# Outputs queued later, eight value tiles, and gathers issued set by set in a four-stage residual kernel

## The chip, the cores and the metric

The kernel runs on one core of a Trainium2 chip. The metric is the device time of one execution in microseconds; lower is better. Three runs of the kernel before gave 448.71, 450.39 and 457.47 us, median 450.39 us. The profile is of one more execution of 449.91 us.

## The reference, cut to what matters

`x` is 128 items (B) by 32 rows (T) by 256 columns (D), in fp32. Four residual steps follow one another:

```python
x = x + einsum('bct,bcd->bdt', x, w0[cond])            # L0: a 32x32 mix per item
x = x + attention(x)                                    # L1
x = x + einsum('bct,bcd->bdt', x, w2[subj])             # L2
x = x + einsum('bct,bcd->bdt', x, w3[subj]) + bias[subj]  # L3
```

L1 takes each item's 32 rows as tokens. It projects them to 8 query heads and 4 key and value heads of 32, normalises (RMS) and rotates queries and keys, writes the new keys and values into a paged cache (blocks of 16 positions, found through a table of 257 blocks per item), and attends over a window of the last 128 positions:

```python
k_all = k_blocks[block_tables]; v_all = v_blocks[block_tables]
scores = einsum('bghtd,bgsd->bghts', q, k_all) * 256**-0.5
p = softmax(where(allowed, scores, -inf)); o = einsum('bghts,bgsd->bghtd', p, v_all)
x = x + o @ Wo.T
```

## The kernel before, in words

**Tiling.** The 128 items are taken four at a time: 32 groups `n` (NT), whose 4 x 32 tokens fill the 128 partitions. A group has two halves of heads `u = 2n, 2n+1` (NU = 64 units) and two *sets* of cache rows `w = 2n, 2n+1` (NW = 64 sets), each of two items. "A pair" in this text is the two sets of one group, and two steps of the second stage.

**First stage** (about the first 145 us): L0, the projections, norms and rotations, group by group (`a_slot`), and the new keys and values scattered to `fresh` in DRAM (line 373). In its last part GpSimd already gathers the old rows of sets 0 to 7.

**Second stage** (the rest): one step `j` for each unit. Around the change the work of a set goes like this:

1. `old_rows(w)` (line 344): GpSimd gathers 88 rows of 4 KB from the cache into slot `w % 8` of `win`. It waits until set `w - 8`, which had the slot, was moved by the sync queue (`s_vals`) and its keys were transposed by TensorE (`s_kt`).
2. `new_rows(w)` (line 351): GpSimd gathers over them the rows that this call has itself written to `fresh`. It waits for the landing of `old_rows(w)`.
3. `keys(w)` (line 840): TensorE transposes the keys in step `j = w - 4`.
4. `values(W)` of the sync queue (line 300): four DMAs of 48 KB carry the value half of the slot, interleaved, to a value tile `vals`. They wait for the new rows and for TensorE's products of set `W - VRING` (`s_pv`), which had the tile.
5. `values(n)` of TensorE (line 875): probabilities times values for both sets of group `n`, in step `j = 2n + 2`.
6. TensorE projects (891) and mixes L2 and L3 as one product with a 128 x 128 matrix (897) in step `2n + 3`; ScalarE adds the bias into `x4[n % 2]` (742), in step `2n + 4`; the sync queue stores it (309). GpSimd spreads that matrix out of `mix` (336, `expand`); it waits until the mix of group `n - 2` is over (`s_l2`).

**What sets the order.** Every engine runs its instructions in program order, and nothing is scheduled by a tool: the order is the loops' own. The sync queue issues the moves of sets W = 0, 1, 2, ... and behind those of each odd set W one output, n = (W - 5) / 2, which waits for `x4` of that group. GpSimd's loop is over groups: the new rows of two sets, the old rows of the next two, one `expand`. `x4` has two buffers, so ScalarE's line 742 for group n waits for the output of group n - 2.

Of the kernel before, what the change touches and what calls it, by code (L numbers as in the profile page):

```python
# [22 lines left out]
NT = B // TB  # L23
# [17 lines left out]
NU = GSZ * NT  # L41
NW = 2 * NT
RING = 8
VRING = 4
SRING = 3
KRING = 8

# [28 lines left out]
def wait(eng, sem, value):  # L76
    if value > 0:
        eng.wait_ge(sem, value)


def build(nc, x, choices, spread_choices, tables, bias, w0, w2, w2t, w3, wqkv, wo, q_scale, k_scale,
# [3 lines left out]
    with ctx:  # L85
        def sb(name, shape, dt=F32):
            return ctx.enter_context(nc.sbuf_tensor(name, shape, dt))

        def sem(name):
            return ctx.enter_context(nc.semaphore(name))  # L90
# [7 lines left out]
        mix = sb("mix", [P, NT, T])  # L98
# [58 lines left out]
        def cut(n):  # L157
            a = work[:, at[0]:at[0] + n]
            at[0] += n
            assert at[0] <= WORK, at[0]  # L160
            return a
# [21 lines left out]
        kt = [cut(2 * KEYS).rearrange("p (o e k) -> p o e k", o=RUN, e=2) for _ in range(4)]  # L183
        vals = [cut(4 * P).rearrange("p (e c k) -> p e c k", e=2, c=2) for _ in range(VRING)]
        pts = cut(4 * 2 * G * P).rearrange("p (n h k) -> p n h k", n=2, h=GSZ)
        ot = [cut(GSZ * P).rearrange("p (h b t) -> p h b t", h=GSZ, b=TB) for _ in range(2)]
        wbd2 = [cut(P) for _ in range(2)]
# [57 lines left out]
        s_win = [sem(f"new_rows_loaded{k}") for k in range(RING)]  # L245
        s_vals = [sem(f"values_moved{k}") for k in range(VRING)]
        s_kt, s_kc = sem("keys_transposed"), sem("keys_ready")
        s_s, s_max, s_e, s_pt, s_pc, s_pv = (sem(n) for n in (
            "scores", "maxima", "probs", "probs_transposed", "probs_t_ready", "pv_done"))
        s_rl, s_rs, s_rbc, s_ot, s_wo, s_w23 = (sem(n) for n in (  # L250
            "sum_recips", "recips_spread", "recips_copied", "o_normed", "wo_done", "mix23_ready"))
        s_x2, s_l2, s_x4 = (sem(n) for n in ("x2_ready", "mix23_done", "x4_ready"))
# [16 lines left out]
        @block.sync  # L269
        def _(sp):  # L270
            sp.dma_start(smalli[:, 0:3], choices).then_inc(s_cho, 16)
            sp.dma_start(kvt_i, spread_choices).then_inc(s_spc, 16)
            for k, w in enumerate((w2, w2t, w3)):
                sp.dma_start(wsubj[:, k], w.rearrange("s c d -> c s d")).then_inc(s_wsubj, 16)
            sp.dma_start(xall[:, 0:NT // 4, :], xv[:, 0:NT // 4, :]).then_inc(s_x[0], 16)
            sp.wait_ge(s_mixg[0], 16)
            sp.dma_start(d_w[0], xmix[:, :]).then_inc(s_mixd[0], 16)
            sp.wait_ge(s_mixd[0], 16)
            sp.dma_start(wc[:, :, :], mixv[0]).then_inc(s_mix[0], 16)
            sp.wait_ge(s_w23s, 1)  # L280
            sp.dma_start(d_w23.rearrange("s (c d) -> c s d", c=T), wsubj[:, 3]).then_inc(s_w23d, 16)

            for k in range(2):
                sp.wait_ge(s_itemg[k], 16)
                sp.dma_start(newv[2 * k], items[:, k]).then_inc(s_items, 16)
            sp.dma_start(xall[:, NT // 4:NT // 2, :], xv[:, NT // 4:NT // 2, :]).then_inc(s_x[1], 16)
            sp.dma_start(xall[:, NT // 2:NT, :], xv[:, NT // 2:NT, :]).then_inc(s_x[2], 16)

            sp.wait_ge(s_mixg[1], 16)
            sp.dma_start(d_w[1], xmix[:, :]).then_inc(s_mixd[1], 16)  # L290
            sp.wait_ge(s_mixd[1], 16)
            sp.dma_start(mix[:, :, :], mixv[1]).then_inc(s_mix[1], 16)

            def values(W):
                r, m = W % RING, W % VRING
                sp.wait_ge(s_win[r], 16 * (W // RING + 1))
                wait(sp, s_pv, W - VRING + 1)
                for e in range(2):
                    for o in range(2):
                        sp.dma_start(vals[m][WR * o:WR * (o + 1), e], win[WQ * e:WQ * e + WR, r, o:RUN:2, P:2 * P]).then_inc(s_vals[m], 16)  # L300

            sp.wait_ge(s_qtc, NT)
            for W in range(NW + 4):
                if W < NW:
                    values(W)
                n = (W - 5) // 2
                if W % 2 == 1 and n >= 0:
                    sp.wait_ge(s_x4, n + 1)
                    sp.dma_start(outv[n], x4[n % 2]).then_inc(s_out[n % 2], 16)
            for k in range(2):  # L310
                sp.wait_ge(s_out[k], 16 * (NT // 2))

        @block.gpsimd
        def _(pool):
# [20 lines left out]
            def expand(dst, src, sm):  # L335
                nc.gpsimd.tensor_tensor(dst.rearrange("p (b d) -> p b d", b=TB),  # L336
                                        src.unsqueeze(1).broadcast_to([P, TB, T]),
                                        bmask.unsqueeze(2).broadcast_to([P, TB, T]), ALU.mult).then_inc(sm, 1)

            def old_rows(w):  # L340
                r = w % RING
                wait(pool, s_vals[(w - RING) % VRING], 64 * ((w - RING) // VRING + 1))
                wait(pool, s_kt, w - RING + 1)
                pool.indirect_dma_start(out=win[0:WP, r].rearrange("p o e -> p (o e)"), out_offset=None, in_=partv[0],  # L344
                                        in_offset=bass.IndirectOffsetOnAxis(ap=widx[0:WP, 0, w:w + 1], axis=0),
                                        bounds_check=NCACHE * PARTS - 1, oob_is_err=False).then_inc(s_old[r], 16)

            def new_rows(w):
                r = w % RING
                pool.wait_ge(s_old[r], 16 * (w // RING + 1))  # L350
                pool.indirect_dma_start(out=win[0:WP, r].rearrange("p o e -> p (o e)"), out_offset=None, in_=partv[1],  # L351
                                        in_offset=bass.IndirectOffsetOnAxis(ap=widx[0:WP, 1, w:w + 1], axis=0),
                                        bounds_check=B * NI * PARTS - 1, oob_is_err=False).then_inc(s_win[r], 16)
# [47 lines left out]
                new_rows(w)  # L401
            pool.wait_ge(s_mix[1], 16)
            pool.wait_ge(s_qtc, NT)
            for n in range(NT):
                w = RING + 2 * n
                for k in (w - 2, w - 1):
                    if RING <= k < NW:
                        new_rows(k)
                for k in (w, w + 1):
                    if k < NW:  # L410
                        old_rows(k)
                wait(pool, s_l2, n - 1)
                expand(wbd2[n % 2], mix[:, n, :], s_w23)

        @block.vector
        def _(dve):
# [328 lines left out]
        def _(pe):  # L745
# [117 lines left out]
            def values(n):  # L863
# [3 lines left out]
                for k in range(2):  # L867
                    W = 2 * n + k
                    pe.wait_ge(s_vals[W % VRING], 64 * (W // VRING + 1))
                    for e in range(2):  # L870
# [91 lines left out]
```

## Time and profile before

| | |
|---|---|
| median of three runs | 450.39 us (448.71 to 457.47) |
| profiled execution | 449.91 us, its span 448.1 us |
| TensorE matmul busy | 365.5 us (82%), 6026 instructions |
| VectorE, ScalarE, GpSimd busy | 285.8 us (64%), 248.1 us (55%), 208.7 us (47%) |
| mean granted TensorE clock | 0.929 of full |
| DMA | 63.44 MB, mean 142 GB/s; gathers' queue 27.4%, sync and ScalarE queue 24.1% of 16 engines |

The span is from the first to the last instruction. 1.8 us of the execution lie outside it. In the profile's strip of 40 slices (11.2 us each) the second stage begins in slice 13. Busy shares are means over both stages; a share says nothing by itself of what an engine waits for. For that the waits, the chain of waits and the timelines are read, whose rows stand below. "Idle before, releaser" is the time an engine stood still before an instruction and what ended it. A DMA that an engine issues is short on that engine (about 1 us on GpSimd) and lands some us later.

### The profile page before, as it was taken

How to read it: one execution, taken by the hardware profiler on the slowest of the kernel's cores; microseconds unless marked ns; L12 is line 12 of the kernel's file. 1: busy time of each engine (PE TensorE's matmuls, PEld its weight loads, DVE VectorE, ACT ScalarE, POOL GpSimd, SP SyncE). 2: the span in 40 equal slices, each digit the busy share in tenths (PEclk: the TensorE clock that was granted, in tenths of full speed). 3: DMA queues.
4: the chain of work that ended last, by engine and by line, in shares of the span. 5: the costliest groups of instructions: out<-in, count | busy, mean ns of one | idle time of the engine just before them, and what ended most of it. 6: DMA issues, size and time to landing. Idle time of an engine off the chain costs nothing.

```text
span 448.1 us, 15974 instructions
## 1 busy us (share of the span) xinstructions
PE 365.5 (82%) x6026; PEld 244.9 (55%) x6026; DVE 285.8 (64%) x1021; ACT 248.1 (55%) x912; POOL 208.7 (47%) x239
## 2 busy tenths in 40 slices
PE   1409799999979698889887979679869897889885
PEld 0205466666644375666565656456647675656663
DVE  4880999889992275647474656655664573755772
ACT  3854477776652564744464745665563744655561
POOL 3204556458735544445355454644554455544200
PEclk9999999999999798989698989998996996988997
DMA  7999715112211855655756646675565655665430
GB/s 233 413 346 357 236 39 158 41 37 77 79 59 55 175 119 135 146 134 124 125 135 142 156 113 135 155 156 135 131 145 141 141 131 125 142 150 137 101 80 26
DMA packets 71068, 63.44 MB, mean 142 GB/s; under 512 B 28283, under 2 KB 63147, under 8 KB 70480
## 3 DMA queue, kind: packets, MB, share of 16 engines
q0 software_dynamic: 20608, 31.64, 27.4%
q1 hardware_dynamic: 47600, 27.43, 24.1%
q10 hardware_dynamic: 2784, 3.35, 2.3%
q8 instruction: 49, 0.80, 0.8%
q14 instruction: 27, 0.22, 0.2%
HBM read 58.02 MB, written 15.76 MB: 165 GB/s over the span
## 4 chain that ended last, share of the span: by engine, by line
DMA 36%; PE 15%; issue 11%; POOL 5%; DVE 1%; POOLq 0%; ACT 0%; DVEq 0%
DMA win<-cache,widx 27%; DMA win<-fresh,widx 9%; POOL win L351 4%; PE banks L859 4%; PE banks L891 3%; PE banks L875 3%; PE banks L840 2%; PE banks L850 2%; PE banks L884 1%; DVE work L628 1%; POOL win L344 1%; DMA fresh<-work,toki 1%; PE banks L897 0%; POOLq L351 0%; POOLq L344 0%
## 5 line engine op out<-in xcount | busy, mean ns | idle before, releaser
L351 POOL DMA_INDIRECT win<-fresh,widx x64 | 67.6, 1056 | 116.1 <-DMA win<-cache,widx 101.5
L722 ACT ACTIVATE work<-work 128x176 f32<-128x176 f32 x256 | 109.4, 431 | 0.7 <-DVE work L597 0.6
L628 DVE COPY work<-banks 96x1024 f32<-96x1024 f32 x64 | 78.1, 1221 | 37.7 <-PE banks L859 37.1
L714 ACT COPY work<-banks 128x352 f32<-128x352 f32 x64 | 28.7, 449 | 115.4 <-PE banks L840 115.2
L597 DVE CUSTOM_DVE_ANT_0 work<-banks,masks 128x176 f32<-128x176 f32 x256 | 71.4, 334 | 15.6 <-PE banks L850 15.0
L344 POOL DMA_INDIRECT win<-cache,widx x64 | 67.2, 1049 | 26.1 <-issue 21.0
L859 PE MATMUL banks<-cst,work 128*96 128x128 f32 x512 | 78.3, 303 | 0.0
L859 PEld LDWEIGHTS banks<-cst,work 128*96 128x96 f32 x512 | 61.7, 139 | 4.6 <-issue 1.4
L840 PE MATMUL banks<-cst,win 88*128 88x88 f32 x256 | 33.4, 255 | 37.7 <-DMA win<-fresh,widx 37.1
L811 PE MATMUL banks<-wqkv_sb,work 128*128 128x512 f32 x128 | 60.8, 598 | 0.0
L840 PEld LDWEIGHTS banks<-cst,win 88*128 88x128 f32 x256 | 23.8, 147 | 56.1 <-issue 54.5
L722 ACT ACTIVATION_READ_ACCUMULATOR work<-work 128x1 f32 x256 | 48.5, 189 | 0.0
L618 DVE TENSOR_TENSOR work<-banks,work 128x256 f32<-128x256 f32 x32 | 13.6, 425 | 54.3 <-issue 48.6
L875 PE MATMUL banks<-work 96*32 96x64 f32 x2048 | 40.4, 234 | 6.4 <-issue 4.1
L373 POOL DMA_INDIRECT fresh<-work,toki x32 | 34.2, 1069 | 19.5 <-DVE work L585 11.7
L850 PE MATMUL banks<-work,qt 32*32 32x176 f32 x2048 | 41.4, 356 | 1.9 <-ACT work L714 1.1
L891 PE MATMUL banks<-wo_sb,work 128*128 128x256 f32 x128 | 41.1, 448 | 0.7 <-DVE work L618 0.7
L875 PEld LDWEIGHTS banks<-work 96*32 96x32 f32 x2048 | 34.0, 118 | 11.6 <-issue 5.4
L796 PE MATMUL banks<-xall,work 128*128 128x256 f32 x64 | 20.6, 409 | 15.4 <-POOL work L336 15.4
L891 PEld LDWEIGHTS banks<-wo_sb,work 128*128 128x128 f32 x128 | 25.2, 219 | 14.3 <-issue 11.8
L811 PEld LDWEIGHTS banks<-wqkv_sb,work 128*128 128x128 f32 x128 | 22.2, 194 | 15.6 <-issue 15.6
L742 ACT ACTIVATE work<-banks,biast 128x256 f32<-128x256 f32 x32 | 15.2, 475 | 24.6 <-PE banks L897 24.6
(136 smaller groups left out, 507.7 us busy)
## 6 DMA issues: line engine op xcount, KB each, us to landing
work<-win SPq DMA_DIRECT2D x256, 48.0 KB
fresh<-win SPq DMA_DIRECT2D x2, 2048.0 KB, 9.4
out<-work SPq DMA_DIRECT2D x32, 128.0 KB
xall<-x SPq DMA_DIRECT2D x2, 1024.0 KB, 14.0
fresh<-work ACTq DMA_DIRECT2D x1, 2048.0 KB, 27.6
xall<-x SPq DMA_DIRECT2D x1, 2048.0 KB, 19.7
d_w<-xmix SPq DMA_DIRECT2D x2, 512.0 KB, 4.4
win<-cache,widx POOLq DMA_INDIRECT x64, 5.4
```

Source lines behind the costliest of these rows:

```text
L344: pool.indirect_dma_start(out=win[0:WP, r].rearrange("p o e -> p (o e)"), out_offset=None, in_=partv[0], in_offset=bass.IndirectOffsetOnAx ...
L351: pool.indirect_dma_start(out=win[0:WP, r].rearrange("p o e -> p (o e)"), out_offset=None, in_=partv[1], in_offset=bass.IndirectOffsetOnAx ...
L373: pool.indirect_dma_start(out=rowv, out_offset=bass.IndirectOffsetOnAxis(ap=toki[:, k:k + 1], axis=0), in_=kvr[r], in_offset=None, bounds_ ...
L597: ins = v.tensor_tensor_reduce(runs(prob[u % SRING][:, g], WR), runs(ps[g][:, 0:KEYS], WQ), runs(masks[:, u // GSZ], WQ), 1.0, MASKED * 25 ...
L628: v.tensor_copy(pts[0:PR, (j // GSZ) % 2, j % GSZ].rearrange("p (r k) -> p r k", r=2), pspt[0:PR]).then_inc(s_pc, 1)
L722: e = a.activation(p, p, ACT.Exp, bias=nmax[u % SRING][:, g:g + 1], scale=-1.0, accum_out=rsum[n % 2][:, G * h + g:G * h + g + 1])
L811: last = mm(psq[k % 4][:, :], x1t[k % 2][:, d], wqkv_sb[:, d, :], start=(d == 0), stop=(d == 1))
L840: last = nc.tensor.transpose(psm[:, WP * o:WP * (o + 1)], win[0:WP, w % RING, o, 0:P], ident[0:WP, 0:WP])
L850: last = mm(ps[g][T * b:T * (b + 1), 0:KEYS], qt[r, n, b, h], kt[(2 * n + b // 2) % 4][r, :, b % 2], start=True, stop=True)
L859: last = nc.tensor.transpose(pspt[0:PR, q // 4, P * (q % 4):P * (q % 4 + 1)], prob[u % SRING][:, g, PR * c:PR * (c + 1)], ident)
L875: last = mm(pso[HD * g:HD * (g + 1), 2 * T * b:2 * T * (b + 1)], vals[W % VRING][0:PR, e, c, HD * g:HD * (g + 1)], pts[0:PR, n % 2, :, fir ...
L891: last = mm(psm[:, 0:D], ot[n % 2][:, h].rearrange("p b t -> p (b t)"), wo_sb[:, h, :], start=(h == 0), stop=(h == 1))
```

## The change

Three edits, all in the second stage:

- `VRING` goes from 4 to 8: eight value tiles, so the moves of set W wait for the products of set W - 8, not W - 4. (`s_vals` becomes eight semaphores, and `old_rows(w)` waits for the one of slot `w % 8`.)
- The output of group n stands behind the moves of set 2n + 9 in the sync queue, before behind those of set 2n + 5.
- GpSimd's loop is over sets: old rows of set w, then new rows of set w - 3; behind each odd set one `expand`.

```diff
-VRING = 4
+VRING = 8
+BEHIND = 3
+AFTER = 9
...
-            for W in range(NW + 4):
+            for W in range(NW + AFTER - 1):
                 if W < NW:
                     values(W)
-                n = (W - 5) // 2
+                n = (W - AFTER) // 2
                 if W % 2 == 1 and n >= 0:
                     sp.wait_ge(s_x4, n + 1)
                     sp.dma_start(outv[n], x4[n % 2]).then_inc(s_out[n % 2], 16)
...
-            for n in range(NT):
-                w = RING + 2 * n
-                for k in (w - 2, w - 1):
-                    if RING <= k < NW:
-                        new_rows(k)
-                for k in (w, w + 1):
-                    if k < NW:
-                        old_rows(k)
-                wait(pool, s_l2, n - 1)
-                expand(wbd2[n % 2], mix[:, n, :], s_w23)
+            for w in range(RING, NW + RING):
+                if w < NW:
+                    old_rows(w)
+                if RING <= w - BEHIND < NW:
+                    new_rows(w - BEHIND)
+                n = (w - RING) // 2
+                if (w - RING) % 2 == 1:
+                    wait(pool, s_l2, n - 1)
+                    expand(wbd2[n % 2], mix[:, n, :], s_w23)
```

On GpSimd, in the middle of the second stage, one turn of the loop of the kernel before reads so (`win<-fresh` are new rows, `win<-cache` old rows; the number behind `old_rows_loaded` is the slot of the ring):

```order
L351 DMA win<-fresh,widx 88x1024 [waits old_rows_loaded4]
L351 DMA win<-fresh,widx 88x1024 [waits old_rows_loaded5]
L344 DMA win<-cache,widx 88x1024 [waits keys_transposed,values_moved2]
L344 DMA win<-cache,widx 88x1024 [waits keys_transposed,values_moved3]
L336 TENSOR_TENSOR work<-mix,cst 128x128 [waits mix23_done]
L351 DMA win<-fresh,widx 88x1024 [waits old_rows_loaded6]
L351 DMA win<-fresh,widx 88x1024 [waits old_rows_loaded7]
```

and of the changed kernel so (lines are two further down):

```order
L346 DMA win<-cache,widx 88x1024 [waits keys_transposed,values_moved6]
L353 DMA win<-fresh,widx 88x1024 [waits old_rows_loaded3]
L346 DMA win<-cache,widx 88x1024 [waits keys_transposed,values_moved7]
L353 DMA win<-fresh,widx 88x1024 [waits old_rows_loaded4]
L338 TENSOR_TENSOR work<-mix,cst 128x128 [waits mix23_done]
L346 DMA win<-cache,widx 88x1024 [waits keys_transposed,values_moved0]
L353 DMA win<-fresh,widx 88x1024 [waits old_rows_loaded5]
```

The new rows that wait for slot 6 stood, before, right behind the old rows of slots 6 and 7 and the `expand`; now three sets' old rows and three sets' new rows stand between a set's old rows and its new rows.

On the sync queue the second stage began like this (`work<-win` are the moves, 4 for each set; `out<-work` an output):

```order
L292 DMA mix<-d_w 128x32x32
L300 DMA work<-win 48x2x128 x24
L309 DMA out<-work 128x256
L300 DMA work<-win 48x2x128 x8
L309 DMA out<-work 128x256
```

and begins like this now:

```order
L294 DMA mix<-d_w 128x32x32
L302 DMA work<-win 48x2x128 x40
L311 DMA out<-work 128x256
L302 DMA work<-win 48x2x128 x8
L311 DMA out<-work 128x256
```

The first output moved from behind the moves of 6 sets to behind those of 10; from there on each pair has 8 moves and one output, as before.

## Rows read from the trace of the kernel before

**Rows 1.** Page: the chain that ended last, shares of the span by line

```profile
DMA win<-cache,widx 27%; DMA win<-fresh,widx 9%; POOL win L351 4%; PE banks L859 4%; PE banks L891 3%; PE banks L875 3%; PE banks L840 2%; PE banks L850 2%; PE banks L884 1%; DVE work L628 1%; POOL win L344 1%; DMA fresh<-work,toki 1%; PE banks L897 0%; POOLq L351 0%; POOLq L344 0%
```

**Rows 2.** Waits, 160 to 448 us: engine line waited for: us, times, longest

```profile
POOL win L351 <- DMA win<-cache,widx: 101.5, 29, 6.6
...
PE banks L840 <- DMA win<-fresh,widx: 34.7, 22, 3.1
PE banks L875 <- issue: 4.1, 4, 2.1
```

**Rows 3.** Timeline of GpSimd: start, length, line, tiles, idle time before and releaser

```profile
277.60 1.06 POOL L351 DMA_INDIRECT win<-fresh,widx  x1 [4.91 <-DMA win<-cache,widx]
278.96 1.05 POOL L351 DMA_INDIRECT win<-fresh,widx  x1 [0.30 <-PE banks L840]
280.32 1.04 POOL L344 DMA_INDIRECT win<-cache,widx  x1 [0.30 <-issue]
...
282.74 0.41 POOL L336 TENSOR_TENSOR work<-mix,cst 128x128 f32<-128x128 f32 x1
285.47 1.06 POOL L351 DMA_INDIRECT win<-fresh,widx  x1 [2.32 <-DMA win<-cache,widx]
```

**Rows 4.** Timeline of TensorE, one late set of keys

```profile
300.52 0.49 PE L840 MATMUL banks<-cst,win 88*128 88x88 f32 x4 [2.60 <-DMA win<-fresh,widx]
...
306.72 0.50 PE L840 MATMUL banks<-cst,win 88*128 88x88 f32 x4
```

**Rows 5.** Timeline of TensorE, a pair of sets without a wait

```profile
344.12 0.49 PE L840 MATMUL banks<-cst,win 88*128 88x88 f32 x4
...
346.54 0.50 PE L840 MATMUL banks<-cst,win 88*128 88x88 f32 x4
...
351.21 0.50 PE L840 MATMUL banks<-cst,win 88*128 88x88 f32 x4
```

**Rows 6.** PE PEld DVE ACT POOL busy us by stretch, granted clock, DMA share, GB/s

```profile
344.12:351.21 7.09, 6.99 (x177) 5.08 (x175) 5.48 (x22) 4.95 (x20) 3.41 (x4) 1.00 0.54 132
302.10:305.50 3.40, 3.40 (x42) 2.32 (x42) 1.75 (x3) 1.10 (x6) 1.16 (x2) 0.50 0.35 94
159.50:424.90 265.40, 225.81 (x5048) 162.25 (x5045) 160.18 (x610) 144.65 (x579) 129.00 (x141) 0.90 0.59 136
```

**Rows 7.** Timeline of TensorE, key transposes of set 8 and set 63

```profile
168.87 0.49 PE L840 MATMUL banks<-cst,win 88*128 88x88 f32 x4
...
424.90 0.49 PE L840 MATMUL banks<-cst,win 88*128 88x88 f32 x4
```

**Rows 8.** Sync queue: two rows of its timeline, then ns min/median/max of one issue

```profile
146.98 21.14 SPq L300 DMA_DIRECT2D work<-win  x24
...
284.17 6.25 SPq L300 DMA_DIRECT2D work<-win  x8
...
L300 SPq DMA_DIRECT2D work<-win x240: 582/600/1822, 163.0 to 433.8; - x120
...
L309 SPq DMA_DIRECT2D out<-work x32: 332/349/1651, 168.8 to 445.9; - x32
```

**Rows 9.** Gathers of line 344, then of line 351: issue to landing

```profile
DMA to landing us min/median/max: 4.3/5.4/6.9
...
DMA to landing us min/median/max: 5.6/6.0/9.4
```

**Rows 10.** Timeline of GpSimd at the start of the second stage

```profile
160.46 1.05 POOL L344 DMA_INDIRECT win<-cache,widx  x1 [3.21 <-DMA work<-win]
...
163.35 1.06 POOL L351 DMA_INDIRECT win<-fresh,widx  x1 [1.39 <-DMA win<-cache,widx]
```

**Rows 11.** Waits of the sync queue, whole program

```profile
SPq L78 <- PE banks L875: 59.1, 30, 5.5
SPq L309 <- ACT work L742: 37.1, 21, 5.9
...
SPq L311 <- DMA out<-work: 1.4, 1, 1.4
```

## The prediction, made before the changed kernel ran

> **What bounds the kernel now.** I read the views in this order: the chain of waits, the waits of each engine in the second stage, the timelines around the longest ones, then the busy times by stretch.
>
> The chain that ended last spends 27% of the span in gathers of old rows and 9% in gathers of new rows [rows 1]; no engine's own work has more than 4%. The waits say where: GpSimd stands 101.5 us before gathers of new rows, because the old rows of the same set have not landed, and TensorE stands 34.7 us before key transposes, because the new rows have not [rows 2]. The timeline of GpSimd shows the loop that makes it so [rows 3]: old rows issued at 280.32, nothing to do after the expand at 282.74, 2.32 us of standing until they land, new rows only at 285.47. The cycle closes on itself: the next old rows stand behind the new rows, and the new rows behind the landing of the old. Two turns of new rows, 277.60 and 285.47, are 7.9 us apart; others are longer.
>
> TensorE pays twice. At 300.52 it has waited 2.60 us, and the step that follows takes 306.72 - 300.52 = 6.20 us [rows 4] where the same step without a wait ahead of it takes 351.21 - 346.54 = 4.67 us [rows 5]. [...]
>
> A pair of sets that waits for nothing takes 351.21 - 344.12 = 7.09 us [rows 5], and TensorE's matmuls are busy for 6.99 of it at the full clock [rows 6]: without late gathers TensorE is the bound. From the transposes of set 8 to those of set 63 the kernel needs 424.90 - 168.87 = 256.0 us [rows 7] for 27.5 pairs, 9.31 us each.
>
> **What the change does, part by part.**
>
> *TensorE's stretch from set 8 to set 63.* 27 pairs of 7.09 and a last step of 4.67 us are 196.1 us; against 256.0 us that is **-59.9 us**, if no gather is late. [...]
>
> *Does GpSimd keep up?* Of its own work a pair needs four gathers 1.36 us apart (277.60 to 278.96) and an expand of 0.41 us with a gap of 0.3, 6.1 us [rows 3]. That is under 7.09. The order now puts three sets between old and new rows of one set, at least 3 x 1.36 x 2 = 8 us; old rows land in 5.4 us, 6.9 at most [rows 9]. So the 101.5 us go.
>
> *The ring of eight slots.* This is what is late next. New rows of set w land; its values are moved; the old rows of set w + 8 go out; three sets later, and one gather further, its new rows; they land. That is 8 steps of T us per set, of which 3 T are the distance of three sets, so 5 T = move + 0.3 + 1.36 + landing of new rows. The trace has no landing of a move by itself, so it is bounded. From below: a set's four moves take 4 x 0.60 + gaps = 2.5 us to issue [rows 8] and the last output of the program, on idle DMA engines, lands 1.4 us after its issue [rows 11]: 3.9 us. From above: in the burst at the start the moves of set 1 begin some 2.7 us after 146.98 [rows 8] and release GpSimd at 160.46 [rows 10]: 10.5 us. I take 7, the middle, since the DMA engines are busy 0.59 of the loop [rows 6], which lies between. New rows land in 6.0 us, bounds 5.6 and 9.4 [rows 9]. 5 T = 7 + 0.3 + 1.4 + 6.0 = 14.7, 5.9 us for a pair: under 7.09, so **0**. By the upper ends it is 10.5 + 0.3 + 1.4 + 9.4 = 21.6, 8.6 us for a pair, and the ring decides.
>
> *Eight value tiles.* The sync queue waited 59.1 us for TensorE's products (line 78) [rows 11], hidden behind the gathers. The moves of set W waited for products in step W - 2; now these are four steps earlier, behind the landing of the set itself. Without it the cure of GpSimd's order would stop here. Worth 0 by itself, and necessary for the term above.
>
> *The output moved.* It passes the moves of four more sets on the sync queue: 16 moves. It waited 37.1 us for ScalarE [rows 11] and held back the moves behind it; four sets later `x4` is ready. The new danger is ScalarE, which reuses `x4` for group n + 2 in step 2n + 8, while the output of group n leaves behind the moves of set 2n + 9, whose keys TensorE transposes in step 2n + 5. From there to the reuse are some 8.4 us (a pair, the rest of a step); the moves take 2.5, the issue 0.35 [rows 8], the landing lies between 1.4 and 8 (the upper end of the move without its issue): 7.5 us with the middle. Hidden; by the upper end it shows 2.4 us, and only where the set has landed no earlier than TensorE asks for it.
>
> *The sync queue's own work:* 8 moves in 6.25 us in a row with a long issue among them, 0.35 us for the output [rows 8]: 6.6, under 7.09. **0**.
>
> *Expand's wait.* Each expand now holds two gathers of old and two of new rows behind it. The mix of group n - 2 is over at least two pairs before the transposes of set 2n + 8, so 14.18 - 2.42 = 11.8 us before those of set 2n + 7, whose new rows are the second gather behind the expand: 0.3 + 0.4 + 0.3 + 1.4 + 6.0 = 8.4 us. Hidden with 3.4 us to spare; at a landing of 9.4 just so.
>
> *The start.* The first new rows of the loop (set 8) went out at 163.35 [rows 10], behind the old rows of sets 8 and 9; now they are behind those of 8 to 11, which need the moves of set 3. Four sets' moves take 4 x 2.6 from 146.98, and land up to 8 us later: 165.4, new rows at 167 and landed at 173, against 168.87 for the transposes: at most +4. Sooner moves help the sets behind. I take **+3**.
>
> *Stalls that are no wait.* Line 875 on TensorE has 4.1 us in four stalls with no releaser [rows 2], each of which can bring a spell at half clock. The change does not touch them, and the 7.09 us do not have them: **+3**.
>
> Before set 8 and behind set 63 nothing changes. Sum, against the profiled execution: 449.9 - 59.9 + 3 + 3 = **396 us**. The median of the runs, 450.39, is 0.5 us above it, too little to correct for.
>
> **The rivals.**
>
> *A, the DMA engines stretch the landings, and the ring of eight slots decides.* The same bytes go in 200 instead of 256 us: 0.59 x 265.4 us of DMA work in about 207 us is a share of 0.76. For it: at the start, where moves and gathers are in flight together, a set's move took up to 10.5 us; the moves of 4 more sets are now early, and new rows go out while old ones are still under way. Against: the share stays under 1, and the stretch 344.12 to 351.21 has 0.54 without a late set. [...] From the rows: half way between my values and the upper ends 5 T is 18.2, a pair 7.3; at the upper ends 8.6. The time is 27.5 x (7.3 to 8.6) in place of 27.5 x 7.09: +5 to +42 us, with the spells at half clock inside, 401 to 438. As its middle I take 8.0: 421 us.
>
> *B, the wait only changes its name.* GpSimd would stand before old rows for the moves as it stood before new rows for the old. Then a pair stays near 9.3, 442 to 459 us. For it: 59.1 and 37.1 us of waits on the sync queue. Against: exactly these two are taken away by the same change. Landings would have to go past every upper end.
>
> *C, slower: the sync queue becomes the bound.* Place: line 302, the issue of a move. Its median is 0.60 us but single ones take up to 1.82 [rows 8]. If two queues in flight make long issues the rule, the queue sets the pace: at a mean of 1.2 us a pair takes 8 x 1.2 + 0.6 = 10.2 us, 27.5 x (10.2 - 9.31) = +24 us, 474 us. It makes the kernel slower by over 2% from a mean issue of 1.13 us on. Against: the set of eight at 284.17 took 6.25 us with one long issue among them.
>
> **How the numbers follow.** Forecast, TensorE is the bound, 388 to 400 us: 0.62. A, 401 to 438: 0.27. B: 0.07. C and the like: 0.04. The predicted time is the likeliest case, 396 us. The lower end of the range is the sum without the two surcharges and with 2 us for the bound's own scatter: 388. The upper end takes in half of A: 420, which leaves out about 0.2. Within 2% means 441 to 459 us, about what a measurement here can tell from no change: faster 0.89, within 0.07, slower 0.04.
>
> **What would show it.** Right: GpSimd's waits for `win<-cache` nearly gone and in their place waits at the expand; pairs of transposes 7.1 us apart; clock near 1.0 in the second stage; DMA share near 0.75; TensorE's matmuls in the chain of waits instead of gathers. Wrong: TensorE still waits for new rows every pair (A), GpSimd waits for moves at old rows (A, B), issues of moves above 0.8 us in the mean (C), or ScalarE stands before line 742 for an output. What makes the number wrong at most is the landing of a move, the one term without a row of its own.

## The result, and the profile after

The changed kernel took 425.25 us (median of 4 runs, 422.7 to 428.37), the kernel before on the same chips 453.93 us. The ratio is 0.946 with a 95% interval of 0.934 to 0.958: 5.4% faster. 396 us was forecast, with a range up to 420. Times in this text are medians of all runs of a kernel; a ratio and its interval leave out the slow ones, over 1.5% above the fastest of the same kernel, so it can differ from the ratio of the medians. The profiled execution took 424.11 us, its span is 422.3 us.

The page of the changed kernel, line by line against the page before:

```profile
span 422.3 us, 15970 instructions
...
PE 357.4 (85%) x6026; PEld 237.9 (56%) x6026; DVE 284.1 (67%) x1021; ACT 246.4 (58%) x912; POOL 207.3 (49%) x239
...
PEclk9999999999999968899989989999999969999999
...
PE 53%; issue 6%; DMA 5%; SPq 2%; DVE 1%; POOL 1%; ACT 0%; POOLq 0%; DVEq 0%
```

Gathers had 36% of the chain of waits before [rows 1]; all DMA together has 5% now, and TensorE 53%, before 15%. (That TensorE had no more than 4% before is so of its single lines only.) The waits of the second stage (engine line waited for: us in total, times, longest) answer to [rows 2]:

```profile
POOL work L338 <- PE banks L898: 76.8, 29, 6.7
POOL win L353 <- issue: 16.3, 53, 0.4
PE banks L876 <- issue: 9.8, 8, 2.5
PE banks L851 <- issue: 4.4, 5, 1.4
PE banks L841 <- DMA win<-fresh,widx: 3.2, 1, 3.2
PE banks L892 <- issue: 1.5, 1, 1.5
```

GpSimd's 101.5 us before new rows are gone. Its free time stands at the expand now, 76.8 us, where it costs nothing. TensorE waits once for new rows, 3.2 us at set 8, and not again in 55 steps. But "issue", time in which nothing that the profile shows was waited for, went from 4.1 us to 15.7 us. One such stall in TensorE's timeline (start, us, engine line op tiles, idle before and releaser):

```profile
213.96 0.49 PE L841 MATMUL banks<-cst,win 88*128 88x88 f32 x4
214.39 1.25 PE L876 MATMUL banks<-work 96*32 96x64 f32 x61
217.84 0.30 PE L876 MATMUL banks<-work 96*32 96x64 f32 x3 [2.20 <-issue]
218.07 1.08 PE L860 MATMUL banks<-cst,work 128*96 128x128 f32 x8
219.08 0.89 PE L851 MATMUL banks<-work,qt 32*32 32x176 f32 x32
219.89 2.07 PE L892 MATMUL banks<-wo_sb,work 128*128 128x256 f32 x4
...
222.71 0.52 PE L841 MATMUL banks<-cst,win 88*128 88x88 f32 x4
```

TensorE stops for 2.20 us in the middle of a run of 64 like products, at no wait of the program, and this step takes 8.75 us in place of 4.67. The stretches (busy us and instructions of PE, PEld, DVE, ACT, POOL; granted clock, DMA share, GB/s) show the second half of the price, then a step without such a stall, then the whole from set 8 to set 63:

```profile
219.20:222.50 3.30, 3.30 (x48) 1.90 (x51) 1.70 (x3) 0.00 (x0) 0.21 (x1) 0.51 0.84 190
181.44:186.78 5.34, 5.30 (x129) 3.78 (x129) 3.47 (x14) 3.64 (x17) 4.09 (x4) 1.00 0.73 163
172.80:400.30 227.50, 209.29 (x4826) 148.54 (x4827) 149.94 (x572) 135.63 (x549) 119.70 (x132) 0.96 0.64 153
```

After the stall the granted clock is 0.51 of full from 219.20 to 222.50. The stretch from set 8 (172.82) to set 63 (400.32) takes 227.5 us, before 256.0 [rows 7]; of 27.5 clean pairs it would be 196.1. Where this excess of 31.4 us lies can be told step by step: from the transposes of an odd set to those of the next even one it takes 2.41 to 2.44 us, as in the clean pair of [rows 5]; all of the excess is in the steps from an even set to an odd one, which hold the values (line 876), the densest instructions of TensorE in the timeline above: 61 of them in 1.25 us, where line 851 has 32 in 0.89.

The excess has three parts. The 13 stalls of over 0.3 us are 15.3 us. The granted clock is 0.50 of full in five spells of 3.4 us, one behind the wait of set 8, the other four at the stalls of 2.20, 1.62 and 2.52 us, two in a row at the last. Before, the step of 6.20 us [rows 4] that had one such spell in it [rows 6] was 1.53 us longer than the clean one of 4.67 [rows 5]; at this price the five are some 7.7 us, an estimate. Some 8 us are left, without any idle time of TensorE over 0.3 us: the step from 181.44 takes 5.34 us, not 4.67, at the full clock. What makes such steps longer no run here shows.

### The profile page after: what moved, and what is told of

It is laid out like the page before. It is cut to its first block, busy times and chain, and to the rows that moved or that the text cites. A ratio compares the mean times of both kernels' runs of the same rounds, so it can differ in the third digit from the quotient of the medians.

```text
span 422.3 us, 15970 instructions
## 1 busy us (share of the span) xinstructions
PE 357.4 (85%) x6026; PEld 237.9 (56%) x6026; DVE 284.1 (67%) x1021; ACT 246.4 (58%) x912; POOL 207.3 (49%) x239
## 4 chain that ended last, share of the span: by engine, by line
PE 53%; issue 6%; DMA 5%; SPq 2%; DVE 1%; POOL 1%; ACT 0%; POOLq 0%; DVEq 0%
PE banks L860 14%; PE banks L876 9%; PE banks L892 8%; PE banks L851 8%; PE banks L841 6%; PE banks L885 4%; PE banks L898 3%; DMA win<-fresh,widx 3%; SPq L302 2%; DMA work<-win 2%; DVE work L629 1%; DMA fresh<-work,toki 1%; POOL win L346 0%; POOL fresh L375 0%; DVE work L567 0%
## 5 line engine op out<-in xcount | busy, mean ns | idle before, releaser
L353 POOL DMA_INDIRECT win<-fresh,widx x64 | 66.4, 1038 | 22.2 <-issue 21.2
L860 PE MATMUL banks<-cst,work 128*96 128x128 f32 x512 | 71.2, 284 | 0.0
L860 PEld LDWEIGHTS banks<-cst,work 128*96 128x96 f32 x512 | 56.5, 131 | 3.7 <-issue 0.6
L876 PE MATMUL banks<-work 96*32 96x64 f32 x2048 | 42.0, 223 | 12.1 <-issue 9.8
L338 POOL TENSOR_TENSOR work<-mix,cst 128x128 f32<-128x128 f32 x32 | 12.5, 392 | 76.9 <-PE banks L898 76.8
L892 PE MATMUL banks<-wo_sb,work 128*128 128x256 f32 x128 | 38.9, 428 | 2.2 <-issue 1.5
L892 PEld LDWEIGHTS banks<-wo_sb,work 128*128 128x128 f32 x128 | 23.2, 201 | 14.0 <-issue 12.0
L812 PEld LDWEIGHTS banks<-wqkv_sb,work 128*128 128x128 f32 x128 | 22.0, 192 | 15.3 <-issue 15.3
```

The costliest lines, as they stand in the source:

```text
L812: last = mm(psq[k % 4][:, :], x1t[k % 2][:, d], wqkv_sb[:, d, :], start=(d == 0), stop=(d == 1))
L860: last = nc.tensor.transpose(pspt[0:PR, q // 4, P * (q % 4):P * (q % 4 + 1)], prob[u % SRING][:, g, PR * c:PR * (c + 1)], ident)
L876: last = mm(pso[HD * g:HD * (g + 1), 2 * T * b:2 * T * (b + 1)], vals[W % VRING][0:PR, e, c, HD * g:HD * (g + 1)], pts[0:PR, n % 2, :, fir ...
L892: last = mm(psm[:, 0:D], ot[n % 2][:, h].rearrange("p b t -> p (b t)"), wo_sb[:, h, :], start=(h == 0), stop=(h == 1))
```

## The experiments

**What a stall is.** DMA queue q8, which the page calls "instruction", has 49 transfers of 16,384 bytes in either kernel (page before and after, part 3), 0.80 MB; TensorE has 12,533 records in the trace, which is 256 to a transfer. In the kernels with the merged products, below, it is 46 transfers and 11,765 records, 256 again. From these counts I take q8 to bring TensorE its instructions in blocks of 256. I counted the records of TensorE up to the end of each stall over 0.3 us between sets 8 and 63, key transposes left out, and took the remainder by 256:

```
kernel   stalls  remainder at the end of each            transfer's end to stall's end, us
before      4    194 193 193 193                          1.44 1.94 1.06 1.37
after      13    194 193 193 193 194 194 194 193          1.25 to 1.61 in all 13
                 194 194 194 193 193
```

Every stall ends at the same place of a block of 256 instructions, its border, and 1.06 to 1.94 us after a 16 KB transfer has ended, in the changed kernel some 1.4 us. So I take a stall to be a late block. (Why the remainder is 193 or 194 and not 0 the trace does not show; instructions ahead of the first record would make it so.) I take the border to which transfer i belongs to be one block ahead, and the time at which TensorE crosses the border before it as the time of its request. Both are assumptions: in the kernel before 3 of 40 transfers begin up to 1.24 us sooner than that. Counted so, the transfer begins 1.45 us later in the kernel before (median) and 1.87 us later in the changed one, at most 5.0; it takes 1.2 us, and 1.4 us more pass. From one border to the next TensorE takes 4.5 us at the fastest in the changed kernel, so a transfer that begins over 1.9 us late can make it stop, by an estimate from these figures. Counted one by one: in neither kernel did a stall follow a transfer that began less than 1.98 us after its border. Of the 39 transfers of the changed kernel 19 began later than that, and 13 of them brought a stall; of the 40 of the kernel before 11 did, and 4 of them brought one. So a single transfer that began some 2 us late was enough for a stall.

**Theory T**, a guess at the cause: moves and gathers stand ahead of TensorE's blocks on the DMA engines, and dense stretches meet the late ones. **Rival R1:** TensorE outruns its blocks whatever the traffic. Besides, the parts of the change were put to the test. Expectations stand as they were on record before each run.

**The parts of the change, each left out.** GpSimd's order alone:

```diff
-VRING = 8
+VRING = 4
-AFTER = 9
+AFTER = 5
```

> The changed kernel with four value tiles and the outputs where they were: GpSimd's order alone. The explanation so far (the order ends GpSimd's wait, the tiles and the outputs are needed with it): the moves of set 2n+4 wait for the products of group n in step 2n+2, and from there moves 2.5 + 4.1, old rows' issue 1.4 and landing of new rows 5.7 us lead to the transposes of set 2n+9 in step 2n+5: 14 us, and 2.8 us more to the products of group n+2, so 8.4 us for a pair, 9.2 with a spell at half clock in each: 435 to 450 us, TensorE waits for new rows again. Rival (the tiles and outputs are worth nothing, GpSimd's order is all of it): 420 to 428 us as in the changed kernel.

Measured 470.81 us, ratio to before 1.038 (1.029 to 1.047): slower than before. TensorE waits for new rows again, as expected, but the time lies 20 us above the range given.

```profile
POOL win L346 <- DMA work<-win: 111.6, 27, 6.4
PE banks L841 <- DMA win<-fresh,widx: 54.9, 26, 5.0
```

GpSimd waits for moves as long as it waited for old rows before, and TensorE waits 20 us more than before. New rows now stand behind the old rows of three later sets, whose slots are not free: an account from the waits, not tried by itself.

Tiles and outputs alone, GpSimd's loop of before:

> The changed kernel with GpSimd's loop of before (new rows, new rows, old rows, old rows, expand): eight tiles and late outputs alone. Explanation: GpSimd's own cycle through the landing of the old rows stays, 446 to 456 us, GpSimd's waits for win<-cache near 100 us. Rival (the sync queue's waits of 59 and 37 us held the gathers back): 430 us or less.

Measured 449.24 us, ratio 0.988 (0.978 to 0.998), in the range given, GpSimd's wait as expected:

```profile
POOL win L353 <- DMA win<-cache,widx: 98.3, 29, 5.8
```

Outputs where they were (`AFTER = 5`), the rest changed:

> The changed kernel with the outputs where they were, behind the moves of set 2n+5. Explanation: the moves of set 2n+6 wait behind x4 of group n (step 2n+4), and new rows of set 2n+11 are due in step 2n+7: 14.4 us to their landing and 2.4 us to the next but one x4, 8.4 us for a pair without spells at half clock: 432 to 448 us. Rival (the output's place does not matter): 420 to 428 us.

Measured 461.32 us, ratio 1.013 (1.005 to 1.021): 1.3% slower than before, above what I gave either theory. In its trace the sync queue waits 105.5 us for ScalarE at the output and GpSimd 100.5 us for moves. So the new order is a loss where the outputs stay early, with eight tiles (1.013) and more so with four (1.038), and the other two edits are worth 1% without the order. The order and the late outputs with four tiles were not run, so that the eight tiles are needed too is argued from the waits, not shown.

**Traffic.** The next three kernels leave out traffic, and with it the right data: from set 8 on TensorE works on other values. The moves of sets 8 to 63 small:

```diff
+                        if W < VRING:
                             sp.dma_start(vals[m][WR * o:WR * (o + 1), e], ...)
+                        else:
+                            sp.dma_start(vals[m][WR * o:WR * o + 16, e, 0:1, 0:16], win[WQ * e:WQ * e + 16, r, o:o + 1, P:P + 16])
```

> The changed kernel in which the moves of sets 8 to 63 carry only 16 partitions of 64 bytes (the values of later groups are then those of sets 0 to 7): same instructions, same waits, some 25 percent of 16 DMA engines' time less. Theory T: TensorE's stalls in the second stage are late blocks of its own instructions (16 KB, 256 instructions), late because moves and gathers are ahead of them on the DMA engines. T expects the 31 us above clean pairs to fall to under 12 us and the time to 398 to 408 us; the start of a block's transfer comes 1 us instead of 1.9 us (median) after the boundary is crossed. Rival R1: TensorE simply runs through dense stretches faster than blocks can come, whatever the traffic: 25 to 31 us stay, 418 to 426 us.

Measured 409.85 us, ratio 0.896 (0.886 to 0.906). The excess fell from 31.4 to 18.5 us: between the two theories. Small moves and small gathers:

```diff
-                pool.indirect_dma_start(out=win[0:WP, r]..., in_=partv[0], ...)
+                pool.indirect_dma_start(out=full if w < RING else full[:, 0:16], in_=partv[0] if w < RING else slim[0], ...)
```

> The small moves of before, and gathers of sets 8 to 63 that fetch 64 bytes a row in place of 4 KB (other rows of the cache, so the attention of those sets is over other data): same instructions and waits, hardly any DMA traffic in the second stage. Theory T (late blocks of TensorE's own instructions, held up by traffic): a block's transfer starts 0.9 us after the boundary is crossed as in the tail of the program, 2.6 us more bring it to TensorE, under the 4.5 us that 256 instructions need at the least: the 31 us above clean pairs fall to under 6 us, 392 to 400 us. Rival R1 (TensorE outruns its blocks whatever the traffic): the 18.5 us of the small moves stay, 405 to 412 us.

Measured 396.35 us, ratio 0.885 (0.877 to 0.892). Small gathers with full moves:

> The changed kernel with full moves and gathers of 64 bytes a row for sets 8 to 63 (the attention of those sets is over other data). T with the gathers as the larger part (their rows of 4 KB take 0.25 us each of a DMA engine): the excess over clean pairs falls from 31 to under 16 us, 400 to 410 us. If only the sum of both counts beyond a threshold it would be more: under 8 us, 394 to 400. If the moves are the larger part: over 20 us, 412 to 420.

Measured 398.74 us, ratio 0.887 (0.881 to 0.893). The stretches from 180 to 380 us of the changed kernel, then of the small moves, the small gathers and both, in this order:

```profile
180.00:380.00 200.00, 183.35 (x4230) 129.94 (x4232) 132.82 (x508) 120.08 (x487) 110.72 (x122) 0.97 0.66 156
```

```profile
180.00:380.00 200.00, 192.63 (x4525) 137.74 (x4524) 141.80 (x547) 128.47 (x520) 114.11 (x125) 0.99 0.44 114
```

```profile
180.00:380.00 200.00, 195.30 (x4789) 141.71 (x4774) 149.81 (x578) 136.10 (x553) 115.11 (x127) 1.00 0.33 77
```

```profile
180.00:380.00 200.00, 193.90 (x4742) 140.52 (x4744) 150.95 (x578) 134.69 (x544) 113.49 (x126) 1.00 0.11 25
```

| | changed | small moves | small gathers | both small |
|---|---|---|---|---|
| DMA share | 0.66 | 0.44 | 0.33 | 0.11 |
| excess over clean pairs, us | 31.4 | 18.5 | 9.0 | 6.8 |
| stalls over 0.3 us: number, sum in us | 13, 15.3 | 4, 3.6 | 3, 2.8 | 4, 3.0 |
| a block's transfer after its border, us, median and most | 1.87, 5.0 | 1.49, 4.2 | 0.91, 2.8 | 1.15, 3.4 |

The few stalls that are left end at the border too. So T holds for the stalls: with the same instructions and waits, either kind of traffic made small takes away three quarters of their time or more, and R1, which would have kept them, falls, but for the 3 us that are left with both small. In what way the traffic holds the blocks up, on the DMA engines or elsewhere, was not shown. The delay does not simply follow the share, as it is 1.15 us with both small and 0.91 with the gathers alone. For the whole excess T was too bold: 18.5 us where under 12 was expected, 6.8 where under 6, and 398.74 us for the small gathers lies below T's range and in that of the rival with a threshold, which also asked for an excess under 8 us, where it is 9.0.

The table shows one thing more. Small moves and small gathers leave the same few stalls, yet 18.5 and 9.0 us of excess. Less the stalls and the spells at a clock of 0.50 (9.3 us long in all with small moves, 3.4 with small gathers, none with both, at 1.53 us for 3.4 as above), some 8 us are left in the changed kernel, then 11, 5 and 4, estimates from one profile each. So the gathers, whose rows are 4 KB, seem to cost TensorE something besides late blocks, more than the moves, whose rows are 512 bytes. By what, no run here shows.

**When GpSimd gathers.** Behind its wait at the expand GpSimd issues four gathers in 5.1 us, and this is when TensorE comes to the values:

```profile
257.36 0.39 POOL L338 TENSOR_TENSOR work<-mix,cst 128x128 f32<-128x128 f32 x1 [0.89 <-PE banks L898]
258.22 1.07 POOL L346 DMA_INDIRECT win<-cache,widx  x1 [0.47 <-issue]
259.60 1.04 POOL L353 DMA_INDIRECT win<-fresh,widx  x1 [0.30 <-issue]
260.94 1.05 POOL L346 DMA_INDIRECT win<-cache,widx  x1 [0.31 <-issue]
262.30 1.03 POOL L353 DMA_INDIRECT win<-fresh,widx  x1 [0.30 <-issue]
265.17 0.39 POOL L338 TENSOR_TENSOR work<-mix,cst 128x128 f32<-128x128 f32 x1 [1.84 <-PE banks L898]
```

The expand one group later:

```diff
-                n = (w - RING) // 2
-                if (w - RING) % 2 == 1:
+                n = (w - RING) // 2 - 1
+                if (w - RING) % 2 == 1 and n >= 0:
```

> The changed kernel with the expand of each group, and its wait for the mix of two groups back, one group later in GpSimd's order. In the changed kernel GpSimd waits 77 us there, and then issues four gathers in a row, in the step in which TensorE is densest. T: gathers spread over both steps, fewer late blocks, the 31 us become 20 to 27: 413 to 422 us. Rival R2 (only the mean traffic counts, and it is the same): 422 to 428 us.

Measured 414.15 us, ratio 0.920 (0.913 to 0.928), excess 22.0 us, both in T's ranges. GpSimd's waits are spread, which paces it by both steps:

```profile
POOL win L346 <- PE banks L841: 32.0, 13, 4.5
POOL work L338 <- PE banks L898: 27.4, 5, 6.8
```

Both once more, side by side on one chip:

> The changed kernel once more, for a comparison on the same chip with the three below: 420 to 428 us. If the theory of late blocks holds, every stall of TensorE of more than 0.3 us between set 8 and set 63 ends at the same place of a block of 256 instructions again.

> The kernel with the expand one group later, again: T 410 to 418 us, 7 us or more under the changed kernel of this job. Rival (the first result was the chip's or the day's): no further than 3 us from it.

The changed kernel 427.18 us, ratio 0.930 (0.922 to 0.937); the expand later 418.60 us, 0.925 (0.920 to 0.930). The medians lie 8.6 us apart, but the ratios only 0.5%, some 2 us, with intervals that overlap. So this pair does not confirm the 7 us that T asked for; with the first ratios, 0.920 against 0.946, a gain is likely, not proven. The excess with the expand later was 20.8 us, its stalls 10.8 us. The changed kernel's stalls ended at the border again, 14 of 14. Two groups later:

> The expand two groups later than in the changed kernel. With the expand one group later GpSimd still waited 27 us there and already 32 us for key transposes and 17 us for moves. T: what counts is that gathers are spread over the steps; most of it is already so, 408 to 416 us, GpSimd's wait at the expand under 5 us. Rival R4 (GpSimd now runs right behind TensorE and the moves, so new rows come later and TensorE waits for them): over 418 us.

421.11 us, ratio 0.921 (0.913 to 0.928): by the ratio not to be told from one group later, excess 20.8 us. The median lies in R4's range, but R4's mechanism is not there: TensorE's waits show none for new rows. The wait at the expand did not fall under 5 us either; it stayed at 25.4 in four waits.

**TensorE's instructions.** 8 spreading products done as 2:

```diff
-                    for g in range(G):
-                        last = mm(psr[HD * g:HD * (g + 1), P * h:P * (h + 1)], rinv[n % 2][:, G * h + g:G * h + g + 1].broadcast_to([P, HD]), ident, ...)
+                    last = mm(psr[:, P * h:P * (h + 1)], rinv[n % 2][:, P * h:P * (h + 1)], ident, ...)
...
-                    v.reciprocal(rinv[n % 2], rsum[n % 2]).then_inc(s_rl, 1)
+                    v.reciprocal(rinv[n % 2].rearrange("p (k d) -> p k d", d=HD), rsum[n % 2].unsqueeze(2).broadcast_to([P, GSZ * G, HD])).then_inc(s_rl, 1)
```

> The changed kernel with the 8 products of line 885 that spread the reciprocals done as 2 (VectorE writes each reciprocal 32 times, 256 elements in place of 8): 24 TensorE instructions fewer in a pair out of some 390, three blocks fewer in all. T: 256 instructions reach further, the excess falls by a fifth: 412 to 422 us. Rival R3 (the stalls are a matter of the dense products 876 and 851 alone, and wider products cost TensorE what they save): 422 to 430 us.

428.34 us, ratio 0.955 (0.948 to 0.961): no gain, as R3 had it. Its groups and TensorE's waits say why: VectorE's reciprocal takes 1744 ns for 256 elements where it was 193 ns for 8, and TensorE stood 18.3 us before its transposes in 27 steps:

```profile
L625 DVE RECIPROCAL work<-work 128x256 f32<-128x256 f32 x9 | 15.7, 1744 | 0.0
```

```profile
PE banks L841 <- issue: 18.3, 27, 0.7
```

> The last two edits together. T: the gains add up, 408 to 418 us. R2 and R3: 422 to 430 us.

422.94 us, ratio 0.939 (0.933 to 0.946), with the same 0.7 us, in 24 steps; the gains did not add up. Then the reciprocal of 8 elements and a copy that writes them 32 times, and in odd steps TensorE's projection ahead of its scores:

```diff
+                n = (j - 3) // 2
+                if j % 2 == 1 and 0 <= n < NT:
+                    ...
+                    project(n)
                 if 0 <= j + 2 < NU:
                     scores(j + 2)
-                n = (j - 3) // 2
-                if j % 2 == 1 and 0 <= n < NT:
-                    ...
-                    project(n)
```

> The expand one group later, the reciprocals taken once (8 elements) and written 32 times by a copy of VectorE, the 8 spreading products done as 2, and TensorE's projection put ahead of its scores in odd steps. In the run with the merged products VectorE's reciprocal of 256 elements took 1.74 us and TensorE waited 0.7 us for it before the transposes of each odd step; both should go. T: 24 of some 390 instructions of a pair less, a clean pair of 6.95 to 7.1 us, the excess under that of the expand alone: 402 to 412 us. R3 (wider products cost what they save): 410 to 418 us as without.

405.65 us (before 454.22 in the same job). Which of its edits did it was open, so each ran alone, all with the expand later:

> The kernel with the expand later and the 2 merged products by way of a copy, TensorE's order kept. T (fewer instructions mean fewer and shorter stalls at block borders): 404 to 411 us, stalls of TensorE at borders under 7 us. Rival (the order of projection and scores was the gain): 413 to 419 us.

> The kernel with the expand later and TensorE's projection ahead of its scores in odd steps, products not merged: all 12,533 TensorE instructions. T: 411 to 419 us, stalls at borders near 10 us as with the expand alone. Rival (the order was the gain): 403 to 409 us.

> The expand later, the merged products by way of a copy and the projection first, together once more, for a comparison on the same chip: 402 to 408 us, and again under both of the two kernels that have one part each.

Merged with the order kept: 409.35 us, ratio 0.902 (0.895 to 0.908), in T's range, but its stalls are still 10.7 us where T asked for under 7, so T's reason for the gain is not borne out; the 18.3 us before the transposes are gone. Projection first, products as they were: **400.44 us, ratio 0.886 (0.878 to 0.893)**. Both: **399.09 us, 0.887 (0.882 to 0.893)**. I had expected the number of instructions to matter and the order not; the order is the larger gain, and with it the merged products add nothing that can be measured. A pair of the kernel with the projection first, then the start and the end of a step without a stall:

```profile
246.38 0.52 PE L841 MATMUL banks<-cst,win 88*128 88x88 f32 x4
...
248.83 0.50 PE L841 MATMUL banks<-cst,win 88*128 88x88 f32 x4
249.25 1.15 PE L876 MATMUL banks<-work 96*32 96x64 f32 x60
251.00 0.30 PE L876 MATMUL banks<-work 96*32 96x64 f32 x4 [0.59 <-issue]
251.23 1.08 PE L860 MATMUL banks<-cst,work 128*96 128x128 f32 x8
252.15 1.03 PE L892 MATMUL banks<-wo_sb,work 128*128 128x256 f32 x4
253.10 0.58 PE L851 MATMUL banks<-work,qt 32*32 32x176 f32 x32
...
254.21 0.53 PE L841 MATMUL banks<-cst,win 88*128 88x88 f32 x4
...
357.41 0.49 PE L841 MATMUL banks<-cst,win 88*128 88x88 f32 x4
...
361.84 0.52 PE L841 MATMUL banks<-cst,win 88*128 88x88 f32 x4
```

Between the 64 products of line 876 and the 32 of line 851 now stand, behind the 8 of line 860, the 4 long ones of line 892, which take 1.03 us for 8 instructions. Two things are different with it. A clean step is 4.43 us where it was 4.67, and the step between 2.44 where it was 2.41, some 5.7 us less over 27 pairs. And stalls over 0.3 us sum to 4.5 us (10.8 with the expand alone), with all 12,533 instructions: likely because the dense stretch is broken up. The two effects were not run apart.

## Why the prediction was wrong

Point by point, against the profiled execution:

- *GpSimd keeps up, the 101.5 us go:* right. The profile shows no wait for old rows before new rows worth a line.
- *The ring of eight slots, 5.9 us for a pair:* right that it does not decide. From the landing records of the changed kernel a set's moves take 2.8 us to issue and 4.1 us more to land, 7.1 us in all (medians; 7 us were taken for both), new rows 5.7 us (6.0 taken).
- *Eight tiles, the output, the sync queue, the expand's wait, each 0:* right as terms with all three edits together. That the order needs the tiles was said; that it needs the output's new place as well, and is a loss of 1.3% without it, was not.
- *The start, +3:* set 8 is transposed at 172.82 instead of 168.87, +3.95. Right.
- *The stretch from set 8 to set 63, -59.9, with +3 for stalls that are no wait:* **this is the step that failed.** "Stalls that are no wait ... the change does not touch them." It does. The stretch fell by 28.5 us where 59.9 were forecast; in place of the +3 stands an excess of 31.4. Of it 15.3 us are stalls, TensorE's late blocks, and about 6 the four spells at a clock of 0.50 that come with them; 1.5 are the spell behind the wait of set 8, and some 8 are steps that are longer without a stall, for which the prediction had no term and whose cause stays open. The change acts on the late blocks from two sides. More of them are late, 19 transfers in place of 11, with a DMA share in the stretch of 0.64 in place of 0.59. And more of the late ones show, 13 of 19 in place of 4 of 11: TensorE no longer pauses for gathers, which likely gave a block time to come. The sum with the measured term is 449.9 - 59.9 + 4.0 + 31.4 - 1.2 (a shorter end behind set 63) = 424.2 us, and 424.11 was measured.
- *Where it could have been seen:* the four stalls of [rows 2] were called stalls with no releaser and carried over as a constant. Counting instructions up to them gives the remainders 194, 193, 193, 193 by 256, in the trace of before.
- *Rival A, 421 us:* its number lies near the result, its mechanism did not happen. TensorE waited for no gather after set 8, and moves and gathers landed about as soon as taken. What bears on the case is a queue that the prediction did not name: q8, which I take to carry TensorE's instructions. Its transfers began 5.0 us late at most with full traffic and 2.8 with small gathers; how other traffic delays them no run here shows.
- *Rivals B and C:* no. Issues of moves have a median of 601 ns and a mean of 0.71 us, where over 0.8 was the sign of C.
- *The signs named:* the clock in the stretch is 0.96. The DMA share is 0.64 where about 0.75 was named, as the stretch is longer than forecast. Only five of the 28 steps from an even set to an odd one take between 4.67 and 4.75 us, so a pair of 7.1 us is the exception.

The forecast time itself, 396 us, is close to what the kernel takes when the traffic is taken away (396.35). That is a coincidence of terms: there the excess is 6.8 us in place of 3, and set 8 is transposed at 167.52, earlier than before and not 3 us later.

## What to carry to other kernels

When an engine's waits for data are about to go, look at its smallest waits without a releaser and count its instructions up to them. Here the remainder by 256 was 193 or 194 at all 4 stalls before and all 13 after, which spoke for late instruction blocks, and more of them showed once TensorE no longer waited for gathers. Here the order helped more than the number: with long instructions between dense runs of short ones the kernel took 0.886 of the time before, with the merged products 0.902, both with the expand later. To keep bursts of large gathers away from the dense runs is worth a try; the gain here (0.920 and 0.925 against 0.946 and 0.930) was likely, not proven. And the order of gathers that runs ahead needed the queue behind it to be let go earlier too: with the outputs where they were it was slower than before (1.013, with four tiles as well 1.038), and the other two edits without it were worth 1%.

## What the runs showed of the hardware

- TensorE's stalls of over 0.3 us between sets 8 and 63 ended at one place of a block of 256 instructions, 4 of 4 before, 13 of 13 in the changed kernel (0.36 to 2.52 us, each ending 1.25 to 1.61 us after a 16 KB transfer on q8 ended) and 14 of 14 in its second run; waits for gathers are left out. None, before or after, followed a transfer that began less than 1.98 us after its border; of 19 later ones in the changed kernel 13 brought a stall.
- The delay of these transfers changed with the traffic of other queues: its median went from 1.87 us to 1.49 us with small moves, to 0.91 us when gathers fetched 64 bytes a row in place of 4 KB, and to 1.15 us when the moves were small too.
- A stall of 2.20 us was followed by a granted clock of 0.51 in the stretch 219.20 to 222.50; the step took 8.75 us in place of 4.67.
- VectorE's reciprocal took 193 ns for 8 elements a partition and 1744 ns for 256.
- What stays open: the longer steps without a stall (some 8 us in the changed kernel, 11 with small moves, 5 with small gathers), the 6.8 us above clean pairs with hardly any traffic, and how much of the last gain is the shorter clean step, how much the broken-up dense stretch.
